# A recurrent scan over 32 rows: 26 rows of 10 own tokens and 6 rows ahead of them, instead of 16 + 16 rows of 16

## The edit

A pass is now 10 steps (320 tokens in 32 rows): 26 rows hold the core's own 256 tokens (26 rows in the first 6 places, 25 in the last 4), and 6 rows hold the 60 tokens ahead of them. On a core with the second half of a sequence the first of these six rows starts from a given state of plus or minus 1 and not from the row before it. Five passes are made, 50 steps: blind 0 to 2, coarse 3 to 9, base 10 to 19, change 20 to 39, last 40 to 49. Only 10 places of inputs are projected, 8 ahead and 2 inside the steps, half a place in a step. The splits of the recurrent weights into high and low parts are spread over steps 3 to 10; VectorE takes every third piece of the absolute sums of the second and third weight. The transposes of the rounded first token block and the last shift stand behind the loop. The general path, which is not entered when the starts have settled, now projects the inputs again and runs the whole sequence in two windows of 32 passes.

```diff
-MAIN_PASSES = 4
-SKIPPED = 8
+MAIN_PASSES = 5
+SKIPPED = 0
+OWN = 26
+TOKENS_OWN = 256
+PROBE = 1.0
...
+def own_rows(s, steps):
+    full = TOKENS_OWN - steps * (OWN - 1)
+    return OWN if s < full else OWN - 1
+
+def own_spans(steps):
+    spans, at = [], 0
+    for s in range(steps):
+        here, row, n = [], 0, own_rows(s, steps)
+        while row < n:
+            width = min(n - row, P - at % P)
+            here.append((at // P, at % P, row, width))
+            row, at = row + width, at + width
+        spans.append(here)
+    return spans
...
-    BASE = MAIN - 3 * STEPS
+    FIRST_BLOCK = 1 + max(s for s in range(STEPS) if SPANS[s][0][0] == 0)
+    BASE = MAIN - 4 * STEPS
...
-            return ("base", "change", "last")[(t - BASE) // STEPS]
+            return ("base", "change", "change", "last")[(t - BASE) // STEPS]
...
-        X_JOBS = [(BLIND + i // 2, i % 2) for i in range(2 * (STEPS - AHEAD))]
+        X_JOBS = [(BLIND + i, 1) for i in range(2 * (STEPS - AHEAD))]
...
-        READY = (5, 21, 37)
-        MEAN = (13, 29, 45)
+        READY = (4, 20, 34)
+        MEAN = (12, 26, 40)
         AT_ONCE = 2
+        SPLIT_AT = (3, 3, 4, 4, 5, 5, 6, 6, 7, 8, 9, 10)
...
+        def act_abs(i, since):
+            if i == 0:
+                return [m for m in (2 * since, 2 * since + 1) if 0 <= since < PIECES // 2]
+            return [m for m in (3 * since, 3 * since + 1) if m < PIECES]
+
+        def dve_abs(i, since):
+            return [m for m in (3 * since + 2,) if i and m < PIECES]
...
-        TOKENS, GAINS, MAXIMA, SCALES, ROUNDED = (LAST + BLK_STEPS + i for i in (1, 2, 3, 4, 5))
+        TOKENS, GAINS, MAXIMA, SCALES, ROUNDED = (LAST + FIRST_BLOCK + i for i in (1, 2, 3, 3, 4))
...
-                if s == STEPS - 1:
-                    if t + 1 == MAIN:
-                        pe.wait_ge(ffn.xqT_sb, 1)
-                    shift(t + 1)
+                if s == STEPS - 1 and t + 1 < MAIN:
+                    shift(t + 1, carry_h)
...
-                if t == ROUNDED + 1:
-                    transpose_rounded(ffn, 0)
             turn_rows(MAIN - 1, main_count)
+            transpose_rounded(ffn, 0)
+            pe.wait_ge(ffn.xqT_sb, 1)
+            shift(MAIN, carry_h)
...
                 act.wait_ge(turned_ps, c.kept(t))
-                j, sj = s // BLK_STEPS, s % BLK_STEPS
-                act.activation(hist[:, j, :, sj * OWN:(sj + 1) * OWN],
-                               rows_bank[t % 2][:, 0:P].rearrange("p (k c) -> p k c", k=KC)[:, :, 0:OWN], ACT.Identity)\
-                    .then_inc(hist_done, 1)
+                for j, column, row, n in SPANS[s]:
+                    last = act.activation(hist[:, j, :, column:column + n],
+                                          rows_bank[t % 2][:, 0:P].rearrange("p (k c) -> p k c", k=KC)[:, :, row:row + n],
+                                          ACT.Identity)
+                last.then_inc(hist_done, 1)
...
-                if 3 <= t < 3 + SPLITS // 2:
-                    if t == 3:
-                        dve.wait_ge(whh_hi_done, KC + 1)
-                    split_weight(2 * (t - 3))
-                    split_weight(2 * (t - 3) + 1)
+                if t == SPLIT_AT[0]:
+                    dve.wait_ge(whh_hi_done, KC + 1)
+                for n in range(SPLITS):
+                    if SPLIT_AT[n] == t:
+                        split_weight(n)
+                for i, m in abs_pieces(t, dve_abs):
+                    dve.wait_ge(raw_in[m * LOADS // PIECES], 16 * i + 16)
+                    dve.tensor_reduce(asum[:, i, m:m + 1], raw[:, piece(m)], AX.X, ALU.add, apply_absolute_value=True)\
+                        .then_inc(abs_dve, 1)
...
-                if t == ROUNDED + 1:
-                    dve.wait_ge(root_done, NEWTON + 1)
-                    copy_rounded(ffn, 0)
-            new_start(0, MAIN_PASSES)
+            dve.wait_ge(root_done, NEWTON + 1)
+            copy_rounded(ffn, 0)
+            new_start(MAIN_PASSES % 2, MAIN_PASSES, h_own)
             rest_of_ffn(ffn)
```

More of the change, by code:

```diff
@@ L118, in gru_ffn_program @@
         starts = sb("starts", [P, 2, P], F32)
-        h0 = sb("h0", [P, P], F32)
+        h_given = sb("h_given", [P, 3, P], F32)
+        h_first, h_own, h_head = (h_given[:, i, :] for i in range(3))
+        row_start = sb("row_start", [P, P], F32)
+        turn_rows_by = sb("turn_rows_by", [P, 3, P], F32)
+        carry_head, keep_head, move_head = (turn_rows_by[:, i, :] for i in range(3))
+        left_at = sb("left_at", [P, P], F32)
         hist = sb("hist", [P, NBLK, KC, P], F32)
@@ L284, in x_ready @@
         def x_ready(t):
-            return [AHEAD + n // 2 for n in range(1, len(X_JOBS), 2) if X_JOBS[n][0] == t]
-        READY = (5, 21, 37)
-        MEAN = (13, 29, 45)
+            return [AHEAD + n // 2 for n in range(1, len(X_JOBS), 2) if X_JOBS[n][0] == t - 1]
+        READY = (4, 20, 34)
+        MEAN = (12, 26, 40)
         AT_ONCE = 2
+        SPLIT_AT = (3, 3, 4, 4, 5, 5, 6, 6, 7, 8, 9, 10)
         LOG = MEAN[-1] + 1
@@ L297, in pieces, with abs_pieces @@
                     for m in range(AT_ONCE * (t - t0), min(AT_ONCE * (t - t0 + 1), PIECES))]
-        def abs_pieces(t):
-            return pieces(READY, t)
+        def act_abs(i, since):
[4 more added lines that the diff above has]
+            return [m for m in (3 * since + 2,) if i and m < PIECES]
+        ABS_BY_ACT = [(i, m) for i in range(3) for since in range(PIECES) for m in act_abs(i, since)]
+        ABS_BY_DVE = [(i, m) for i in range(3) for since in range(PIECES) for m in dve_abs(i, since)]
+        def abs_pieces(t, by):
+            return [(i, m) for i in range(3) if t >= READY[i] for m in by(i, t - READY[i])]
         def tanh_pieces(t):
@@ L493, in _ @@
             with pool.If(unsettled != 0):
[L494 to L509, removed]
+                for _ in range(2):
+                    with pool.Fori(0, CHUNKS):
+                        pool.drain().then_inc(pass_ended, 1)
+                        pool.wait_ge(pool_go, 1)
+                        pool.sem_clear(pool_go)
+                        pool.wait_ge(change_a, 1)
+                        pool.tensor_copy(base[:, 0, :], starts[:, 0, :]).then_inc(base_kept, 1)
+                        for s in range(STEPS):
+                            share_of_old(s, starts[:, 0, :] if s == 0 else hcur[:, (s - 1) % 2, :])
+                            if s + 1 < STEPS:
+                                less_base(s, False, s + 1)
+                            whole_state(s)
+                            if s + 1 < STEPS:
+                                pool.wait_ge(less_done, s + 1)
+                                pool.wait_ge(h_full, s + 1)
+                                pool.tensor_copy(base[:, s + 1, :], hcur[:, s % 2, :]).then_inc(base_kept, 1)
+                            if s == HEAD_ROW_PLACE:
+                                pool.tensor_copy(left_at[:, :], hcur[:, s % 2, :])
+                    pool.drain().then_inc(window_ended, 1)
                 token_gains(ffn_again, 0)
@@ L655, in rest_of_ffn @@
                     for oc in range(NOC):
+                        if S is ffn and j == 0 and oc == 1:
+                            pe.wait_ge(start_done, MAIN_PASSES)
                         gate_up(S, NOC * j + oc)
@@ L738, in _ @@
             with pe.If(unsettled != 0):
[L739 to L756, removed]
@@ L757, in _ @@
-                pe.wait_ge(hist_ready, 1)
+                for window in range(2):
+                    pe.wait_ge(window_go, window + 1)
+                    pe.wait_ge(again_in, 16 * (KC + 1))
+                    pe.wait_ge(x_again_in, 16 * (window + 1))
+                    for i in range(STEPS):
+                        at_least(pe, x_again_sb, STEPS * window + i - 1)
+                        for k in range(KC):
+                            for j in range(KC):
+                                last = pe.matmul(bank[4 + i % 2][tile(j), P:], x_again[:, k, tile(i)],
+                                                 wih_again[:, k, j, :], start=(k == 0), stop=(k == KC - 1),
+                                                 skip_group_check=True)
+                        last.then_inc(x_again_ps, 1)
+                    if window:
+                        pe.matmul(shift_bank[:, 0:P], keep_head, h_head, start=True, stop=False, skip_group_check=True)
+                        pe.matmul(shift_bank[:, 0:P], move_head, left_at[:, :], start=False, stop=True,
+                                  skip_group_check=True).then_inc(row_start_ps, 1)
+                    with pe.Fori(0, CHUNKS):
+                        pe.drain().then_inc(pass_ended, 1)
+                        pe.wait_ge(pe_go, 1)
+                        pe.sem_clear(pe_go)
+                        put_gates(0, loop_count)
+                        for s in range(STEPS):
+                            pe.wait_ge(change_done, s + 1)
+                            pe.wait_ge(low_done, s + 1)
```

(90 more changed lines are left out.)

111 lines of the change are left out of this document (68 added, 43 removed).

## The computation

```python
# x: (4, 512, 512) f32, cond: (4, 512); D = 512, H = 2048
def cell(h, x):                                   # GRU, 512 tokens in sequence
    i_r, i_z, i_n = split(x @ W_ih + b_ih, 3)
    h_r, h_z, h_n = split(h @ W_hh + b_hh, 3)
    r, z = sigmoid(i_r + h_r), sigmoid(i_z + h_z)
    n = tanh(i_n + r * h_n)
    return (1 - z) * n + z * h
hs = scan(cell, cond, x)
# feed-forward block, ternary weights, tokens quantised to 8 bits after an RMS norm
def lin(x, w, g):                                 # w1, w2: (H, D); w3: (D, H)
    xq = act_quant(rmsnorm(x, g))                 # round(x * 127 / max|x|) / scale
    s = mean(abs(w))
    wq = round(tanh(w / (s + 1e-8))) * arctanh(s)
    return xq @ wq.T
return x + lin(silu(lin(hs, w1, g1)) * lin(hs, w2, g2), w3, g3)
```

## Where the time went without the edit

| | us |
|---|---|
| time, median of 3 runs (lowest to highest) | 277.11 (276.84 to 277.44) |
| span of the profiled execution, slowest core | 276.9 |
| the eight cores' spans | 273.2 to 276.9 |
| TensorE matmul busy | 200.4 (72%) |
| VectorE busy | 176.9 (64%) |
| ScalarE busy | 161.4 (58%) |
| GpSimd busy | 118.6 (43%) |
| chain that ended last | PE 30%, DVE 22%, POOL 18%, issue 14%, ACT 7%, DMA 4% |

### Its profile

How to read it: one execution, slowest core, us unless ns; L and a number is a source line. 1 busy time by engine, 2 the same in 40 slices (tenths; PEclk the granted TensorE clock), 3 DMA queues, 4 the chain that set the end, 5 groups by cost and what they waited for, 6 DMA issues and landing times.

```text
span 276.9 us, 9055 instructions; the slowest of 8 cores (273.2 to 276.9 us)
## 1 busy us (share of the span) xinstructions
PE 200.4 (72%) x3691; PEld 131.9 (48%) x3694; DVE 176.9 (64%) x509; ACT 161.4 (58%) x446; POOL 118.6 (43%) x244
## 2 busy tenths in 40 slices
PE   0199979999798887777777777655575567987780
PEld 0034334455467766666566656544454345433340
DVE  0012695786557888766678887666666866589840
ACT  2004842355356787867757778676757665568710
POOL 0002216554344344355555555344789623466100
PEclk9999999999999999999999999999959856799597
DMA  6999997100000044430002553400000000000011
GB/s 139 288 329 326 316 312 186 39 0 4 2 2 2 6 154 160 163 140 5 2 5 67 192 153 117 165 2 4 0 4 1 2 0 4 0 0 0 2 38 47
DMA packets 6591, 23.40 MB, mean 85 GB/s; under 512 B 512, under 2 KB 904, under 8 KB 5392
## 3 DMA queue, kind: packets, MB, share of 16 engines
q1 hardware_dynamic: 6080, 22.55, 25.8%
q10 hardware_dynamic: 464, 0.22, 0.4%
HBM read 22.24 MB, written 0.52 MB: 82 GB/s over the span
## 4 chain that ended last, share of the span: by engine, by line
PE 30%; DVE 22%; POOL 18%; issue 14%; ACT 7%; DMA 4%; POOLq 0%; DVEq 0%; SPq 0%; ACTq 0%
PE banks L534 11%; PE banks L576 7%; DMA stage<-w_ih 4%; POOL share_old L366 4%; POOL room_a L376 4%; DVE change_flat L989 3%; PE banks L643 3%; POOL hcur L383 3%; DVE change_hi L993 3%; PE banks L559 2%; DVE share_new L974 2%; DVE banks L961 2%; DVE banks L966 2%; PE banks L625 2%; ACT reset L778 2%
## 5 line engine op out<-in xcount | busy, mean ns | idle before, releaser
L576 PE MATMUL banks<-whh_hi,change_hi 128*32 128x256 f16 x848 | 34.6, 285 | 45.1 <-DVE change_hi L993 44.9
L534 PE MATMUL banks<-stage 128*32 128x384 f32 x512 | 48.0, 508 | 13.1 <-DMA stage<-w_ih 13.1
L366 POOL TENSOR_TENSOR share_old<-update,hcur 128x128 f32<-128x128 f32 x52 | 24.9, 479 | 54.0 <-ACT update L780 51.6
L576 PEld LDWEIGHTS banks<-whh_hi,change_hi 128*32 128x32 f16 x848 | 18.9, 98 | 59.1 <-DVE change_hi L993 57.1
L778 ACT ACTIVATE reset<-banks 128x128 f32<-128x128 f32 x53 | 14.6, 276 | 49.8 <-PE banks L576 49.8
L383 POOL TENSOR_TENSOR hcur<-share_new,share_old 128x128 f32<-128x128 f32 x56 | 27.8, 496 | 18.6 <-DVE share_new L974 17.4
L903 ACT ACTIVATE raw<-raw,at 128x512 f32<-128x512 f32 x48 | 31.7, 710 | 0.0
L534 PEld LDWEIGHTS banks<-stage 128*32 128x32 f32 x512 | 16.3, 114 | 32.0 <-issue 30.4
L896 ACT ACTIVATE scr<-raw 128x512 f32<-128x512 f32 x48 | 29.5, 619 | 0.0
L961 DVE TENSOR_TENSOR banks<-banks,reset 128x128 f32<-128x128 f32 x48 | 14.3, 299 | 20.1 <-ACT reset L778 19.8
L559 PE MATMUL banks<-gates,identf 128*128 128x256 f32 x64 | 25.0, 475 | 0.0
(11 more groups left out here) (162 smaller groups left out, 401.1 us busy)
## 6 DMA issues: line engine op xcount, KB each, us to landing
raw<-w SPq DMA_DIRECT2D x12, 1024.0 KB, 5.5
stage<-w_ih SPq DMA_DIRECT2D x4, 768.0 KB, 14.4
stage<-w_hh SPq DMA_DIRECT2D x3, 768.0 KB, 19.9
stage<-x_t SPq DMA_DIRECT2D x1, 1024.0 KB, 9.1
gains<-g SPq DMA_DIRECT2D x1, 1024.0 KB, 30.4
stage<-w_hh SPq DMA_DIRECT2D x2, 384.0 KB, 22.8
gains<-g SPq DMA_DIRECT2D x2, 256.0 KB, 28.9
stage<-x_res SPq DMA_DIRECT2D x1, 512.0 KB, 7.1
```

The costliest lines, as they stand in the source:

```text
L366: pool.tensor_tensor(share_old[:, :], update, before, ALU.mult).then_inc(old_done, 1)
L534: return pe.matmul(x_home(i)[tile(j), P:], xT[:, k, tile(place(i))], wih[:, k, j, :], start=(k == 0), stop=(k == KC - 1), skip_group_check ...
L576: last = pe.matmul(all_sums(t)[tile(j), HN:UPDATE, :], state[:, tile(k)], w[:, k, j, 0:2 * P], start=False, stop=False, skip_group_check=True)
```

## On the chip

Run time went down by 8.8%.

The changed kernel takes 252.7 us (median of 4 runs, 252.49 to 252.9) against 277.05 us before: ratio 0.9123, 95% interval 0.9104 to 0.9142, 24.35 us less. The forecast was 249 with a range of 244 to 254. All times here are medians over executions in which no die ran longer at a lower clock than the other, since only such executions compare.

A forecast was written before the change was run, and what follows sets the result against it. The prediction took a chain of 56 recurrent steps at four prices to bound the kernel after input projections start arriving; 277.1 - 11 - 12 - 3 - 4 - 1 + 3 = 249.1 us, predicted 249, range 244 to 254.

The forecast's parts named there:

- The input projections: Steps 4 to 12: half an input place per step fits into the latency, 25.5 us instead of 36.6, minus 11.
- The strongest rival: Steps 4 to 12: packing the splits again brings back 4 us or more, time 257 us or above; no chance given.
- the new floor: Steps 4 to 12: two VectorE weight splits keep the first steps at about 3.4 us, the rest near 3.0.
- Four base steps fewer: Base passes run from step 12 to 20 instead of 24: four steps of 3 us, minus 12.
- One step fewer on the difference to the base: Steps 20 to 41, before the roots begin, are 21 instead of 22: minus 3.
- what the absolute sums cost: Absolute sums on VectorE slow some steps of 3.3 us: plus 1.
- The crowded end: Last steps, shared with roots, rounding and first token block: eight instead of nine at 4.2 us, minus 4.
- Behind the loop: Transposes of block 0 and the last shift move behind the loop: plus 2.
- the start: Start of the kernel: the first input is 0.36 MB smaller, minus 1.
- The way to a slower kernel: Starts not found settled: general path runs 2 x 32 x 10 more steps, above 2,300 us; chance of slower 0.035.

## Afterwards

### Why the prediction was right, and which terms were off

**The main cause of the 24.35 us is the shorter pass: less input work in steps 4 to 12, and fewer base steps after them.** These two stretches lost 10.1 and 12.5 us on the profiled cores, 22.6 of 25.9. All stretches are read from the starts of GpSimd's share_old, once in each step.

- The input projections (forecast: minus 11; measured: minus 10.1, and minus 9.6 in the mean of the cores). Right. TensorE did two halves of 1.29 and 1.43 us in each of these steps; with 12 unused halves put back the steps return to 4.2 us and the stretch from 26.2 to 33.0 us, 6.8 of the 10.1. The remaining 3.3 us lie mainly in three distances of the kernel before, 5.48 from its step 7 (its pass boundary), 5.87 from step 9 and 4.89 from step 10, against 4.23, 4.72 (here the boundary) and 4.17 with the halves put back. The 4.89 is the base pass meeting the input work: with the halves let run two steps into the base pass such a step costs 4.88. Around the other two VectorE's weight splits play a part: the base pass, whose products need them, began at step 8 and not at step 10. The chain of waits of the kernel before leaves TensorE twice, at 60.1 and at 69.3 us, and has 1.06 and 1.07 us of splits in it; the second time (start us, us, what):

```profile
69.32 0.56 DVE gates L954
69.88 0.20 DVE whh_lo L1036
70.07 0.38 issue
70.45 0.87 DVE whh_lo L1036
71.32 0.04 issue
71.36 0.62 PE banks L576 x16
```

  With the halves put back the chain stays on TensorE from step 4 until step 11. How the rest divides between splits and pass boundary was not isolated. The strongest rival, that the looser spread of the weight splits made the whole stretch cheap, falls: with the splits packed as before the kernel takes 253.8 us (1.1 more, within the noise of the ratios) and the stretch 28.0 us in the mean instead of 26.7, and with halves and splits both back it is the same 32.98 us. The splits do set the new floor, as forecast (3.4 us): two of them, 1.07 us, stand in the chain of a step of 3.5 us. The term was a little too large for two reasons: the stretch before was 36.3 us and not 36.6, and on three cores a fall of the clock to half at step 4 costs 1.3 us.
- Four base steps fewer (forecast minus 12, measured minus 12.5). Right, and a plain step is 2.96 us in both kernels. The forecast gave 2.97 us for each of twelve steps and 36.95 together, which do not agree (12 x 2.97 is 35.6): the stretch holds also a pass boundary of 3.74 and two steps of 3.52 and 3.02 in which the sums for the second weight begin. The boundary stayed and those two went, with two plain ones; that makes the 12.5, and the sums now begin behind step 20. With one more pass of ten steps the kernel takes 287.5 us, 33.7 more by the ratios to the kernel before, though the weights are then prepared well ahead of the end; so steps set the time and not loads or weights.
- One step fewer on the difference to the base, less what the absolute sums cost (forecast minus 3 plus 1; measured minus 0.4 on the slowest core, minus 1.6 in the mean). The step came off: on cores 0, 1 and 4 the stretch fell from 73.3 to 70.9 us, minus 2.4. The rest of its 3.3 us is one pass boundary more inside the stretch (0.4), the second weight's sums that now begin in it (0.2), and a step of 3.08 us that is gone (0.2). That VectorE now does a third of these sums costs nothing that can be seen: the two steps at the start of the third weight's sums take about 3.53 and 3.37 us in both kernels. What ate the gain was a halt of TensorE in step 38 on five of the eight cores, 0.46 to 1.31 us, with a fall of its clock behind it on three: 0.6 to 2.0 us a core. This is the term that the prediction lacked. The last weight part and the residual tokens are landing just ahead of that step, and on the five cores a 16 KB packet of the instruction queue starts only 1.1 to 1.9 us ahead of the halt, against 2.7 to 3.5 us on the three without one; TensorE goes on 1.3 to 1.5 us after it has landed. With the residual's load moved ahead of the second weight's, that packet starts 2.4 to 4.3 us ahead, the stretch takes 70.9 us on all cores (71.05 at most), and the kernel 251.0 us. Loads at this step do not halt TensorE in every program: with the input halves put back, or one pass more, none of the cores halts.
- The crowded end (forecast minus 4; measured minus 3.0, minus 2.6 in the mean). The mechanism was right and the size was off: the step that went was priced at 4.2 us, the average of the last nine, but that average holds a fixed sum of other work, which stays when a step goes. With the token block taken out of the loop the last two distances are 3.3 us on seven of the eight cores, so a step is worth 3.3; and the block, now in four steps with a last distance of 6.5 us, costs 4.1 us there. What the stretch takes over 3.32 us a step even grew, from 7.3 to 8.0 us in the mean.
- Behind the loop (forecast plus 2; measured plus 1.0, plus 1.5 in the mean), and the start, where the first load is 640 and not 1024 KB (forecast minus 1; measured minus 0.8): right in sign and about in size.
- The way to a slower kernel, that the general path would run, did not happen: the trace ends with the feed-forward block.

In sum the forecast took 28 us off, the profiled cores lost 25.9 and the time 24.35. The gap between the last two is mostly one of runs: with the kernel before the time stands about 1.5 us above the slowest core's span, so that its profiled span of 276.9 us would belong to an execution of about 278.4 us, above its median. With the changed kernel it stands 1.8 to 1.9 us above, 0.3 more, which no experiment here explains. The slowest core also stands further from the others: 1.9 to 3.1 us above the mean of the eight in four executions of the changed kernel, 0.9 to 2.5 in twelve of the kernel before.

### What to carry to other kernels

Price a step stage by stage, from the distance of one instruction in two neighbouring steps, and look in the chain for the engine that fills it: where TensorE fills it, less work on TensorE pays until the next engine's floor. When steps are taken away, give each its bare price, not the average of a crowded stretch, since side work that must be done anyway moves into the steps that are left. And look in the new trace for halts that wait for no semaphore, and at what the DMA queues carry just then, instruction packets too: a load off the chain can still go with a halt of TensorE, and a metric of the slowest of eight cores pays for a halt on any of them.

### What the runs showed of the hardware

- TensorE halted on "issue" for 0.46 to 1.31 us in the middle of a group of 16 matmuls, waiting for no semaphore, on five of eight cores of the changed kernel. On these cores a 16 KB packet of the instruction queue q8 started 1.1 to 1.9 us ahead of the halt, and TensorE went on 1.3 to 1.5 us after its landing; on the other three it started 2.7 to 3.5 us ahead. With 0.5 MB of loads moved away from there it started 3.8 to 4.3 us ahead on seven cores, which took 3.31 or 3.32 us for the step, and 2.4 us on one, which took 3.47. Three other kernels of this case halt there on four or five cores, with the splits packed as before, with the token block behind the loop and with input halves up to step 12; their packet starts 1.4 to 2.3 us ahead on the cores that halt and 2.7 to 3.5 us on the others. That TensorE waited for these instructions is the reading that fits all the cores; it was not tested by itself.
- The clock fell on some cores and not on others, with the same instructions. At step 4 of the changed kernel it fell to half on cores 1, 4 and 6, and the step took 4.57 us instead of 3.25; with twelve more input halves in steps 3 to 10 it fell on none. Core 1 of the changed kernel and then of the kernel with the halves put back, busy us by engine, clock, DMA share, GB/s:

```profile
48.00:50.00 2.00, 2.00 (x15) 0.89 (x17) 1.56 (x6) 1.53 (x5) 0.57 (x1) 0.50 0.01 4
```

```profile
48.00:50.00 2.00, 2.00 (x26) 1.04 (x29) 1.93 (x5) 1.08 (x4) 0.56 (x1) 1.00 0.06 20
```

The Trainium skill ("TensorE: Matmul & The Clock Gate", Part 1) says that the gate has only two levels, 1.2 and 2.4 GHz; the 0.50 and 1.00 of these rows agree. Why only some cores fall stays open.
- In the kernel with one pass more, a 128x128 f32 addition on VectorE with both inputs in SBUF took 0.55 us where GpSimd's share_old (0.46 us) had begun 0.06 us ahead of it, and 0.30 us in the same place of a base step, where one operand is in PSUM. That is most of the difference between 3.25 and 2.96 us a step. In the changed kernel the same addition took 0.38 us where share_old had begun 0.23 us ahead of it, and 0.29 us where it had begun 0.57 us ahead. The Trainium skill ("VectorE: DVE Perf Modes", Two Vector instructions with no wait between them) says that the second SBUF read interface, through which such an addition reads its second input, is shared with GpSimd. The overlap in these rows fits that, and no run here took GpSimd's work away.
